# Cross-attention kernel: q and k stacks written by VectorE and ScalarE in place of DMAs, fold operand broadcast on chip

**Profiler page.** The page is one execution under the profiler, slowest core; times in us unless marked ns, Lnnn a source line. Parts: engine busy times, 40 slices in busy tenths (PEclk is TensorE's granted clock), DMA queues, the critical chain, the costliest instruction groups (busy, mean ns, idle before and its releaser), DMA issues.

```text
span 89.6 us, 2129 instructions; the slowest of 8 cores (85.8 to 89.6 us)
## 1 busy us (share of the span) xinstructions
PE 74.6 (83%) x808; PEld 57.6 (64%) x808; DVE 54.5 (61%) x108; ACT 51.2 (57%) x115; POOL 58.8 (66%) x73
## 2 busy tenths in 40 slices
PE   5998299189969979999932999999999999999700
PEld 5956089066959827777723687558568877879600
DVE  0065509059948039954980436819999887796660
ACT  6009568794949448968920845649945565323420
POOL 7819100280899989989869999079999050758720
PEclk9999999999999999999996558999999999999997
DMA  1989999699979999529999960588000000000023
GB/s 18 227 208 269 291 307 320 158 325 227 268 140 234 337 177 327 234 12 207 218 234 220 220 138 2 125 243 172 1 0 0 7 0 7 0 0 0 0 117 117
DMA packets 7801, 13.68 MB, mean 153 GB/s; under 512 B 982, under 2 KB 3670, under 8 KB 7658
## 3 DMA queue, kind: packets, MB, share of 16 engines
q1 hardware_dynamic: 7648, 13.43, 59.0%
q10 hardware_dynamic: 144, 0.13, 0.4%
HBM read 9.31 MB, written 1.85 MB: 125 GB/s over the span
## 4 chain that ended last, share of the span: by engine, by line
PE 32%; DMA 28%; DVE 19%; SPq 6%; issue 5%; ACT 3%; POOL 2%; POOLq 1%; DVEq 0%; ACTq 0%
DMA fold_sb<-in_fold 8%; DMA q_parts<-q0l 7%; DMA qs<-qs 7%; PE sn L542 5%; PE sn L546 4%; DVE m L1204 4%; DMA fold_sb<-masked_rows 3%; PE st L594 3%; DMA xT_sb<-in_mask 3%; PE pv L618 3%; PE st L636 3%; PE pr L651 3%; SPq L388 2%; DVE wo_sb L1263 2%; PE pr L653 2%
## 5 line engine op out<-in xcount | busy, mean ns | idle before, releaser
L887 ACT ACTIVATE wq_sb<-st 128x512 f32<-128x512 f32 x20 | 11.9, 597 | 11.9 <-PE st L598 6.0
L1204 DVE TENSOR_REDUCE m<-sn 128x8 f32<-128x512 f32 x16 | 10.5, 687 | 10.7 <-PE sn L546 10.7
L1019 POOL TENSOR_TENSOR qx<-qs,consts_sb 128x1024 fp32r<-128x1024 f32 x8 | 15.4, 1950 | 0.0
L1019 POOL TENSOR_TENSOR kx<-ks,consts_sb 128x512 fp32r<-128x512 f32 (+1 forms) x12 | 12.6, 1077 | 0.0
L542 PE MATMUL sn<-kb1h,qm1h 128*128 128x256 f32 x32 | 8.5, 353 | 2.2 <-DMA fold_sb<-masked_rows 1.8
L594 PE MATMUL st<-qm1h,kb1h 128*128 128x256 f32 x32 | 9.8, 329 | 0.1
L595 PE MATMUL st<-qx,kx 128*128 128x256 f32 x32 | 8.2, 280 | 0.0
L542 PEld LDWEIGHTS sn<-kb1h,qm1h 128*128 128x128 f32 x32 | 5.8, 224 | 3.8 <-DMA fold_sb<-masked_rows 2.0
L594 PEld LDWEIGHTS st<-qm1h,kb1h 128*128 128x128 f32 x32 | 6.0, 188 | 2.7 <-issue 0.8
L1026 POOL TENSOR_TENSOR qx<-xT_sb,qx 128x1024 fp32r<-128x1024 f32 x1 | 2.4, 2362 | 8.2 <-ACT qx L845 8.2
L546 PE MATMUL sn<-fold_sb,folds_sb 128*128 128x256 bf16 x32 | 7.3, 316 | 0.0
(11 more groups left out here) (208 smaller groups left out, 199.2 us busy)
## 6 DMA issues: line engine op xcount, KB each, us to landing
qs<-q_parts SPq DMA_DIRECT2D x6, 256.0 KB, 6.1
wq_sb<-in_wq SPq DMA_DIRECT2D x2, 512.0 KB, 7.0
wo_sb<-in_wo SPq DMA_DIRECT2D x1, 1024.0 KB, 9.0
cn_sb<-in_cn SPq DMA_DIRECT2D x2, 256.0 KB, 4.2
cT_sb<-in_cT SPq DMA_DIRECT2D x1, 512.0 KB, 7.0
wkv_sb<-in_wkv SPq DMA_DIRECT2D x1, 512.0 KB, 7.9
fold_sb<-in_fold SPq DMA_DIRECT2D x1, 512.0 KB, 7.0
xT_sb<-in_xT SPq DMA_DIRECT2D x1, 512.0 KB, 8.2
```

The costliest lines, as they stand in the source:

```text
L887: f(pT[unit % RING], ST[unit % 2][:], ACT.Exp, scale=scale).then_inc(ac_ex, 1)
L1019: g.tensor_tensor(dst, src.unsqueeze(2).to_broadcast(shape), sel.unsqueeze(1).unsqueeze(3).to_broadcast(shape), ALU.mult).then_inc(done, 1)
L1204: v.tensor_reduce(m1[:, c // 4, (c % 4) * 8:(c % 4) * 8 + 8], SN[unit % 2][:].rearrange("p (m t) -> p m t", t=CH), AX_X, ALU.max).then_inc ...
```

**Old kernel.**

- time, median of 3 runs: 92.24 us (91.54 to 92.30)
- the profiled execution's own time: 91.43 us
- its span on the slowest core (core 1): 89.6 us
- spans of the cores: 85.8 to 89.6 us
- busy: TensorE, GpSimd, VectorE, ScalarE: 83%, 66%, 61%, 57%
- chain that ended last: TensorE 32%, DMA 28%, VectorE 19%, SyncE's issuing 6%
- longest waits of TensorE, core 1: 3.1 us for `qs` read from `qs` (L636), 1.8 us for the masked rows (L542)
- the same wait for `qs`, cores 0, 4, 6: 1.5, 0.9, 2.3 us
- the same wait for the masked rows, cores 0, 4, 6: 2.9, 2.3, 2.1 us

**Reference program.**

```python
def lora(x, W, A, B): return x @ W + 2.0 * (x @ A @ B)
# layer 0: 32 query heads, 8 key/value heads, head size 16
q, k, v = lora(x, Wq, Aq, Bq), lora(ctx, Wk, Ak, Bk), lora(ctx, Wv, Av, Bv)   # split into heads, k and v repeated
x = x + lora(softmax(q @ k.T / 4) @ v, Wo, Ao, Bo)
# layer 1: over the 512 columns in 8 chunks of 64, 64 channels, 8 heads of 8; q = k = v = ctx
qh, kh, vh = (ctx.transpose(0, 2, 1) @ W.T + b for W, b in zip(split(W_in, 3), split(b_in, 3)))
scores = qh @ kh.T / sqrt(8) + where(mask > 0, 0, -1e9)        # per chunk and head
out = ((softmax(scores) @ vh) @ W_out.T + b_out).transpose(0, 2, 1) * mask + x
x = (out - mean(out)) * rsqrt(var(out) + 1e-5)
```

**Modification.**

- The 16 transfers that spread q and k of layer 1 over the two halves of the partitions are gone. The low parts are computed by VectorE in two halves of 64 rows, and written straight into the stack, one half to the other 64 partitions. The high parts are copied into it, q by VectorE (`place_q1h`) and k by ScalarE (`place_k1h`).
- `fold1`, formerly 128 x 2048 in bf16 from DRAM (512 KB), comes as 96 x 32; GpSimd repeats each element 64 times, VectorE copies the result to the other chunks as before. The masked rows are now loaded without waiting for that copy. Fold matmuls use 102 rows in place of 128.
- Orders: GpSimd does both groups of `cross1(0)` earlier; VectorE does the low parts of pair 1 two maxima later; TensorE adds the low-rank part of q after two more maxima; `wq`'s first half is loaded after the masked rows.
- Buffers: `xn_sb` lies in `wkv_sb`, `mk_sb` in `cn_sb`, so their loads wait for the last value projection; `xh` and `xl` have buffers of their own.

```diff
@@ SyncE
-            def spread_qk1(j, m, high):
...
-                for n in range(2):
-                    to = n if high == (m == 0) else 1 - n
-                    sp.dma_start(dst[to * S:(to + 1) * S, n, :],
-                                 part[n * S:(n + 1) * S, :].bitcast(F32)).then_inc(done, 16)
...
             sp.dma_start(consts_sb[:], consts).then_inc(ld_consts, 16)
+            sp.dma_start(fold1_rows[:], fold1).then_inc(ld_fold1, 16)
...
-            sp.dma_start(fold1_sb[:, :, 0:4].rearrange("p a c n h t -> p a (c n h t)"), fold1).then_inc(ld_fold1, 16)
             sp.dma_start(folds_sb[:], folds).then_inc(ld_fold, 16)
             sp.dma_start(xT_sb[:], xT).then_inc(ld_x, 16)
-            load_wq(0)
             sp.wait_ge(st_km, 16 * 2)
-            sp.wait_ge(dv_fold1, 1)
             for j in range(PAIRS):
                 load_masked(j)
+            load_wq(0)
             load_wq(1)
...
-            for high in (True, False):
-                for m in range(2):
-                    spread_qk1(0, m, high)
...
             stack_q0(0)
-            spread_qk1(1, 0, True)
-            spread_qk1(1, 1, True)
             repeat_maxima0(0)
-            spread_qk1(1, 0, False)
-            spread_qk1(1, 1, False)
             stack_q0(1)
             repeat_maxima0(1)
 
+            sp.wait_ge(pe_v1, PAIRS)
@@ TensorE
                 if c == 0:
                     pe.wait_ge(ld_km, 16 * PAIRS)
                     pe.wait_ge(ld_fold, 16)
+                    pe.wait_ge(po_fold1, 1)
+                    pe.wait_ge(dv_fold1, 1)
...
-            for half in range(2):
-                maxima1(0, 4 + 2 * half)
-                maxima1(0, 5 + 2 * half)
-                project_q0(half)
+            maxima1(0, 4)
+            maxima1(0, 5)
+            project_q0(0)
+            maxima1(0, 6)
+            maxima1(0, 7)
+            finish_q0(0)
+            project_q0(1)
+            finish_q0(1)
@@ ScalarE
+            def place_k1h(j):
+
+                act.wait_ge(ac_qk1h, 2 * j + 2)
+                if j:
+                    act.wait_ge(po_m1, 8)
+                for n in range(2):
+                    f(ks1[(1 - n) * S:(2 - n) * S, n, :], k1h[n * S:(n + 1) * S, :].bitcast(F32),
+                      ACT.Copy).then_inc(ac_ks1, 1)
...
             copy_v1(0, ST[0])
+            place_k1h(0)
...
+                if c == 2:
+                    place_k1h(1)
@@ GpSimd
+            pool.wait_ge(ld_fold1, 16)
+            g.tensor_copy(fold1_sb[0:MROWS, :, 0:4].rearrange("p a c n h t -> p a (c n h) t"),
+                          fold1_rows[:].unsqueeze(3).to_broadcast([MROWS, 2, 16, CH])).then_inc(po_fold1, 1)
+            pool.wait_ge(po_fold1, 1)
+            cross1(0, 0)
             low_part_x()
             low_wq(g, pool, 1, po_wql)
-            cross1(0, 0)
+            cross1(0, 1)
             split_max1(0)
-            cross1(0, 1)
@@ VectorE
-                for m, (hi, lo) in enumerate(((q1h, q1l), (k1h, k1l))):
+                    dve.wait_ge(po_m1, 8)
+                for m, (hi, stacked) in enumerate(((q1h, qs1), (k1h, ks1))):
                     dve.wait_ge(ac_qk1h, j * 2 + m + 1)
...
+                    for n in range(2):
+                        rows, to = slice(n * S, (n + 1) * S), n if m else 1 - n
+                        v.scalar_tensor_tensor(out=stacked[to * S:(to + 1) * S, n, :], in0=PR[m][rows, :],
+                                               scalar=b1_sb[rows, m:m + 1], in1=hi[rows, :].bitcast(F32),
+                                               op0=ALU.add, op1=ALU.subtract).then_inc(dv_qk1l, 1)
+
+            def place_q1h(j):
+
+                dve.wait_ge(ac_qk1h, j * 2 + 1)
+                if j:
+                    dve.wait_ge(po_m1, 8)
+                for n in range(2):
+                    rows = slice(n * S, (n + 1) * S)
+                    v.tensor_copy(qs1[rows, n, :], q1h[rows, :].bitcast(F32)).then_inc(dv_qs1, 1)
...
+            dve.wait_ge(ac_qk1h, 2)
+            mask_k1(0, 0)
             low_qk1(0)
-            mask_k1(0, 0)
-            dve.wait_ge(ld_fold1, 16)
+            place_q1h(0)
+            dve.wait_ge(po_fold1, 1)
...
             max0(0, 1)
-            low_qk1(1)
             max0(0, 2)
             max0(0, 3)
+            low_qk1(1)
+            place_q1h(1)
```

More of the change, by code:

```diff
@@ L62 @@
 FOLDS = F_IDENT + 1
+LROWS = MROWS + PAIRS * PARTS
 def build(nc, xT, xn, cT, cn, mask, wq, wkv, wo, lora_a, lora_b, w1, consts, folds, fold1, out):
@@ L109, in build @@
         ident_sb = folds_sb[:, F_IDENT, :]
+        fold1_rows = sb("fold1_rows", [MROWS, 2, 16], BF16)
         fold1_sb = sb("fold1_sb", [P, 2, NC, 2, 2, CH], BF16)
@@ L115, in build @@
         cT_sb = sb("cT_sb", [P, KT, TOKENS])
-        xn_sb = sb("xn_sb", [P, PAIRS, H])
+        xn_sb = wkv_sb[:].rearrange("p (j k) a m -> p j (k a m)", j=PAIRS)
         cn_sb = sb("cn_sb", [P, PAIRS, H])
-        mk_sb = sb("mk_sb", [P, PAIRS, H])
+        mk_sb = cn_sb
         low_c = sb("low_c", [P, TOKENS])
@@ L143, in build @@
         q1h = sb("q1h", [P, H], F32R)
-        q1l = sb("q1l", [P, H], F32R)
         k1h = sb("k1h", [P, H], F32R)
-        k1l = sb("k1l", [P, H], F32R)
         qm1h = sb("qm1h", [P, NC, 4, CH], F32R)
@@ L171, in build @@
         wqh, wql = woh, wol
-        xh, xl = (qx1[:, 4 + 2 * i:6 + 2 * i].rearrange("p c n h q -> p (c n h q)").rearrange(
-            "p (k t) -> p k t", k=KT) for i in range(2))
+        xh, xl = (sb(name, [P, KT, TOKENS], F32R)[:] for name in ("xh", "xl"))
         kb0h = [kb0h_first[:], o0l[:].rearrange("p a r b q -> p (a r b q)").rearrange(
@@ L217, in build @@
         ld_q0 = pair_sems("ld_q0")
-        ld_q1 = sem("ld_q1")
-        ld_k1 = sem("ld_k1")
         st_km = sem("st_km")
@@ L239, in build @@
         ac_qm1 = sem("ac_qm1")
+        ac_ks1 = sem("ac_ks1")
         ac_km1 = sem("ac_km1")
@@ L262, in build @@
         dv_qk1l = sem("dv_qk1l")
+        dv_qs1 = sem("dv_qs1")
         dv_km1 = sem("dv_km1")
@@ L291, in build @@
         po_p1 = sem("po_p1")
+        po_fold1 = sem("po_fold1")
         po_fold0 = sem("po_fold0")
@@ L489, in project_kv0 @@
                 pe.wait_ge(ac_qk1h, 1)
-                pe.wait_ge(dv_qk1l, 1)
+                pe.wait_ge(dv_qk1l, 2)
                 for j in range(PAIRS):
@@ L515, in project_q0, with finish_q0 @@
                         mm(o, wql[:, r, k * P:(k + 1) * P], xh[:, k, :], start=False, stop=False)
+            def finish_q0(half):
+                bank = (PV[1], ST[1])[half]
                 pe.wait_ge(dv_low, 1)
                 pe.wait_ge(dv_bl, 1)
-                for r, o in parts:
+                for r, o in [(2 * half + i, bank[:, i * TOKENS:(i + 1) * TOKENS]) for i in range(2)]:
                     mm(o, bqh[:, r * P:(r + 1) * P], low_x[:], start=False, stop=False)
@@ L545, in maxima1 @@
                 for hp in range(2):
-                    last = mm(SN[unit % 2][:, hp * 256:(hp + 1) * 256], negc_sb[j],
-                              fold1_sb[:, 0, c].rearrange("p n h t -> p (n h t)"), start=False, stop=(hp == 1))
+                    last = mm(SN[unit % 2][:, hp * 256:(hp + 1) * 256], negc_sb[j][0:LROWS],
+                              fold1_sb[0:LROWS, 0, c].rearrange("p n h t -> p (n h t)"), start=False, stop=(hp == 1))
                 last.then_inc(pe_sn, 1)
@@ L598, in scores1 @@
                         last = mm(bank[:, n * 256 + hp * P:n * 256 + (hp + 1) * P],
-                                  fold1_sb[:, hp, c, n].rearrange("p h t -> p (h t)"),
-                                  mT1[:, j, c // 4, :], start=False, stop=(n == 1 and hp == 1))
+                                  fold1_sb[0:LROWS, hp, c, n].rearrange("p h t -> p (h t)"),
+                                  mT1[0:LROWS, j, c // 4, :], start=False, stop=(n == 1 and hp == 1))
                 last.then_inc(pe_st, 1)
@@ L723, in _ @@
             low_rank(1, ST[1][:, TOKENS:2 * TOKENS], xT_sb)
-            for half in range(2):
-                maxima1(0, 4 + 2 * half)
-                maxima1(0, 5 + 2 * half)
-                project_q0(half)
+            maxima1(0, 4)
[6 more added lines that the diff above has]
+            finish_q0(1)
             pe.wait_ge(ld_cn[1], 16)
             pe.wait_ge(ac_qk1h, 2)
-            pe.wait_ge(dv_qk1l, 2)
+            pe.wait_ge(dv_qk1l, 4)
             pe.wait_ge(ac_v0, 8)
@@ L748, in _ @@
                     pe.wait_ge(ac_qk1h, 4)
-                    pe.wait_ge(dv_qk1l, 4)
+                    pe.wait_ge(dv_qk1l, 8)
                     turn_maxima0(0)
@@ L794, in high_qk1 @@
                 if j:
-                    act.wait_ge((ld_q1, ld_k1)[m], 64 * j)
+                    act.wait_ge(dv_qk1l, 4)
+                    act.wait_ge(dv_qs1, 2)
                     act.wait_ge(dv_km1, 8)
@@ L1041, in cross1 @@
                 chunks = slice(group * 4, group * 4 + 4)
-                if not j and group:
-                    pool.wait_ge(pe_q0, 2)
                 if j:
```

(30 more changed lines are left out.)

**Forecast.** Two DMA waits, at the start and in the middle, lay on the chain that ended last. For core 1, -1 -3 -3 +0.8 +1.8 made about -4.4 us; the slowest core gave about 88.2 us, range 86.2 to 90.3.

**Outcome.** New time over old: 1.107, so slower.

The changed kernel takes 100.54 us (median of 5 runs, 100.39 to 101.01) against 92.12 us before (91.02 to 92.30): a ratio of 1.107, interval 1.1025 to 1.1117. It is 8.4 us slower, and the forecast was 88.2. The profiled execution took 100.54 us, its slowest core (core 5) 98.8 us. All ratios here are of the faster executions alone (neither half of the chip over 1% behind the other at a lower clock, and at most 1.5% above the kernel's fastest), against the kernel before run in the same session (medians 92.63 us for the first three experiments and 92.31 us for the others), so they are not the quotients of the medians.

A forecast was written before the change was run, and what follows sets the result against it.

The forecast's parts named there:

- The masked rows no longer wait for the pattern: At the start: TensorE, which waited 1.8 us for pattern and masked rows, runs through; minus 1.5 us.
- A cross product group and the repeat of the pattern fit into GpSimd's 8.19 us idle: At the start: 2.3 us and 6 us only just fit; low x at 21.5 us; some 1 us gain left.
- The split of the maxima comes one us earlier: On GpSimd: the maxima's split follows cross1's second group, one us earlier than before.
- The rival way to a slower time: GpSimd's copy and cross1 take twice the time beside VectorE, delaying later work 3 us: 94 us; chance of slower 0.04.
- q's store starts and lands earlier, and the 3 us wait for the repeated maxima goes: In the middle: 16 fewer SyncE issues and 2 MB less in queues remove the wait; minus 3 us.
- VectorE's and ScalarE's extra copies cost 0.5 to 1 us: In the middle, between the scores: the added copies cost 0.5 to 1 us, +0.8 in the sum.
- GpSimd, busy for 6.00 of 6.00 us behind the wait, gives 1.5 to 2 us back: Behind the middle wait: busy GpSimd holds the next stage; 1.5 to 2 us lost, +1.8 in the sum.
- Most of the low clock goes, 3 us: In the 6 us behind the middle wait: most of TensorE's 0.52 granted clock goes; minus 3 us.

The follow-up runs named there:

- the first three experiments: Masked copies of k moved earlier in the changed kernel, 97.88 us; 48 matmuls in its TensorE wait, 98.62; four GpSimd products added to the kernel before, 93.95.

**Why the prediction was wrong.**

**The main cause.** GpSimd's new order, which the on-chip stacks made possible, starts its first cross products at 15.78 us in place of 25.17, in the time in which VectorE makes masked copies of k and TensorE needs the low part of x. A masked copy that met a GpSimd product ended only behind it, 0.14 to 0.15 us behind each in the changed kernel. Four masked copies took 5.97 us in place of 1.13, TensorE waited 5.52 us for maxima, its clock fell to half behind the wait, and q of layer 0 started at 27.69 us against 22.15. With GpSimd's order alone put back the kernel took 97.32 us against 100.54: on seven of its eight cores the copies took 1.13 or 1.14 us and q started at 21.07 to 22.36 us, and on the one where they still met a GpSimd instruction they took 3.23 us and q started at 24.65. With the masked copies alone moved ahead of the products they took 1.14 us, but TensorE then waited 4.18 us for the low part of x behind the same products, and the kernel took 97.88 us. Four such products added to the kernel before stretched its own masked copies from 1.13 to 6.13 us and made it 2.4% slower.

This is the largest part that was shown, and not all of the 8.4 us. All five executions of the changed kernel had cores at a clock level of 0.81, and the kernels with one move had none in their profiles, so a part of each fall in time is that clock. Among core spans with a mean granted clock over 0.87, the median span is 95.6 us in the changed kernel (12 of its 40 core spans), 94.15 with the masked copies moved, 92.6 with GpSimd's order back, 89.85 with VectorE's order changed as well, and 87.7 and 88.45 in the kernel before, in two sessions. So on such cores GpSimd's order costs 3.0 us and VectorE's order another 2.75. The other 28 core spans of the changed kernel have a median of 98.05 us, some 2.5 us more.

**Step by step.**

- *The masked rows no longer wait for the pattern, minus 1.5 us: right in kind, 1.1 us in size.* The first maxima's matmuls start at 16.69 us against 17.83, now 0.52 us behind VectorE's copy of the pattern. With the pattern's part of the change alone, the kernel took 91.35 us, ratio 0.983.
- *A cross product group and the repeat of the pattern fit into GpSimd's 8.19 us idle, the low part of x follows at about 21.5 us, and all this gives back half a microsecond: this step failed first.* I counted GpSimd's time alone and put what its products do to VectorE at nothing: 4.8 us in four masked copies. The start of x's low part came near (22.03 us), but not by that sum, as 8.3 us from 9.2 us on end at 17.5. The products wait for the stack from VectorE, whose chain before them is masked copies 3.19 us (GpSimd's casts and repeat hold them too), low parts 3.06, copies 0.88. So the products ran from 15.78 to 22.07 us and the low part of x ended at 24.42, after the 22.15 us at which q of layer 0 started before.
- *The split of the maxima comes one us earlier: wrong.* It started at 36.56 us against 31.31, behind the second group of products (30.43 to 36.62 us), which itself came late with q of layer 0.
- *The rival way to a slower time was GpSimd taking twice its time beside VectorE: the collision was foreseen, and its loser wrong.* GpSimd's pair of products took 4.20 us, as before (4.19). VectorE lost, and TensorE was waiting for it.
- *q's store starts and lands earlier, and the 3 us wait for the repeated maxima goes: half right.* The store took 3.9 us against 6.35, but it started at 37.31 us against 32.23 and landed at 41.17 against 38.58. No wait for `qs` is left, as TensorE reached that place 6.4 us later than before. With GpSimd's and VectorE's orders both mended 1.24 us of the wait came back on the slowest core; what the fewer DMAs alone are worth isn't shown.
- *VectorE's and ScalarE's extra copies cost 0.5 to 1 us: mis-sized.* A piece of 64 rows takes the same 0.74 us as the 128 rows before, so writing in halves doubles it: 3.06 us against 1.4. With copies of 1.84 us and the weights' low part at 1.42 in place of 0.74, VectorE went 6.4 us without a maximum, and TensorE waited 1.3 us on core 5. Moving two maxima ahead took 2.4 us off (97.32 to 94.91 us, in the kernel with GpSimd's order put back). ScalarE's copies (1.27 and 1.29 us) weren't taken apart.
- *GpSimd, busy for 6.00 of 6.00 us behind the wait, gives 1.5 to 2 us back: did not come.* GpSimd was busy for 0.00 of 6.00 us from 48.6 to 54.6 us. And the terms, -4.4 us in all, lead from 92.24 to 87.8 us and not to 88.2; neither is near 100.54.
- *Most of the low clock goes, 3 us: wrong.* On the slowest core two stretches took the place of one: half clock behind the 5.5 us wait, and again within 48.6 to 54.6 us. On six cores a level of 0.81 held from 33 us to the end. With matmuls put into a part of the first wait the kernel took 98.62 us: where the clock stayed at 1.00, q of layer 0 started at 25.72 us, and where it fell to half, at 27.71.

The Trainium skill, SBUF — State Buffer, "Who interferes with whom", says that VectorE and GpSimd share a port pair, that VectorE needs it for a single-source copy in a 2-port mode, and for an instruction with two SBUF inputs beside a GpSimd instruction that reads SBUF, and that whoever comes second blocks for the whole instruction. The trace agrees: taken one by one, the first masked copy (16.24 to 18.22 us) ends 0.14 us after GpSimd's first product (15.78 to 18.08), and the other three end at 20.12, 21.17 and 22.21 us, each 0.14 to 0.15 us behind one of its later products (19.98, 21.03, 22.06):

```profile
15.78 2.30 POOL L1024 TENSOR_TENSOR qx<-qs,consts_sb 128x1024 fp32r<-128x1024 f32 x1 [4.61 <-DVE qs L1200]
...
16.24 1.98 DVE L1209 TENSOR_SCALAR kb1h<-k1h,consts_sb 128x256 fp32r<-128x256 f32 x1
```

So four short copies cost four GpSimd products, here two of 2 us and two of 1 us. Two maxima took 1.28 us beside the product for x's low part (at 22.65 us; 1.29 before), and two low parts, with one input in PSUM, took 1.53 us beside other products (at 44.10 us) as with GpSimd idle (at 11.60 us), also as that page of the Trainium skill has it.

**What stays open.** From 33 us on the clock was 0.81 on six cores. The two without it ended 1.2 to 3.8 us sooner (96.4 and 95.0 against 97.6 to 98.8), so it is a smaller part. It was gone in the profile of every kernel in which the wait was shortened or filled, yet in two of five executions with the filled wait some cores had a mean clock of 0.82 to 0.85, and so had two cores in one of four executions with both orders mended, and in one of four of the kernel before with products added. What sets it off is not shown, nor whether the waits have a part in it. The Trainium skill, TensorE: Matmul & The Clock Gate, Part 1, names a limit of 13/16 of the clock, 0.8125, that takes a whole die. The level agrees; that cores 4 and 5 had it and 6 and 7 of the same die had not does not. The last 2.3% over the kernel before, with both orders mended, wasn't taken apart by a run. Its trace shows the slowest core (92.6 us) as the only one whose masked copies were still held, by x's low part (3.23 us), with q of layer 0 at 25.62 us; the seven others took 88.5 to 90.0 us.

**What to carry to other kernels.**

When a transfer between partitions is replaced by engine copies, count the pieces and not the rows: here 64 rows cost what 128 did. And before GpSimd work is moved into its idle time, look at what VectorE does there: every fast copy or two-input operation with both in SBUF may wait for one whole GpSimd instruction, so put the short copies ahead of the moment that releases GpSimd. Last, ask what the moved work pushes behind itself, as the low part of x was behind the products here; one mended wait showed the next. And look at more than the slowest core: whether the copies met GpSimd differed from core to core, and that comparison within one execution showed the cause more plainly than the times of the kernels.

**What was not expected of the hardware.**

- Four copies of 0.28 us took 5.97 us beside GpSimd's products, and 6.13 us in the kernel before with products added: 5 times as long, while GpSimd's products took 4.20 and 2.13 us a pair there, and 3.75 to 4.19 and 2.04 to 2.48 in the kernel before.
- Masked copies started beside GpSimd's casts and the repeat of the pattern are held as well: 3.19 us for four at 8.38 us.
- Whether copies and product meet can hang on half a microsecond: with GpSimd's order put back, x's low part started at 16.70 us on one core, and the copies took 3.23 us there; it started at 17.19 us or later on the others, and they took 1.13 or 1.14.
- The granted clock has a level of 0.81 that holds for 50 us and more on a busy TensorE, beside the half clock behind waits. In the run with the wait filled, executions with cores at a mean of 0.82 to 0.85 took 99.5 and 100.4 us, those without 97.8 to 98.6.
